# Attention over eight images: image 0's scores and exponentials by halves of its queries

## The edit

Image 0's queries are taken in two halves of 512. Once four of its maxima are placed, the first pair of tiles is made, exponentiated and summed for the first half of the queries (`score_half`, `exp_half`, `sum_half`), and later pairs follow; the second half follows by itself. The second half's chunks use `wide` and `tail`, a pair of banks that holds what were `attn` and `misc`. The order of image 0's and image 1's work on TensorE, ScalarE and GpSimd is rewritten accordingly: among others, image 1's second rounding of the queries (`round_q(1, 1, ...)`) stands behind four half exponentials, and `weigh_values(0, 6)` ahead of the projections of image 2. Images 1 to 7 are computed as before.

```diff
--- before.py
+++ after.py
@@ -98,8 +98,9 @@
 
         scores = [ps(f"scores{u}", [P, PIXELS]) for u in range(2)]
         wide = ps("wide", [P, PIXELS])
-        attn = ps("attn", [P, HALF])
-        misc = ps("misc", [P, HALF])
+        tail = ps("tail", [P, PIXELS])
+        attn = tail[:, 0:HALF]
+        misc = tail[:, HALF:PIXELS]
 
 
         consts_loaded = sem("consts_loaded")
@@ -179,6 +180,9 @@
         attn_copied = sem("attn_copied")
         outcome_staged = sem("outcome_staged")
         sum_done = sem("sum_done")
+        early_scores_made = sem("early_scores_made")
+        early_exp_done = sem("early_exp_done")
+        early_sum_done = sem("early_sum_done")
         last_sum_done = sem("last_sum_done")
         den_made = sem("den_made")
         den_turned = sem("den_turned")
@@ -299,6 +303,29 @@
                 nc.gpsimd.tensor_tensor(key_lo[s % RING][:, :], keyed[s % 2][:, :],
                                         key_hi[s % RING][:, :].bitcast(fp32), ALU.subtract).then_inc(key_lo_done, 1)
 
+            def split_first_q(x_half):
+                half = slice(x_half * HALF, (x_half + 1) * HALF)
+                pool.wait_ge(q_first_done, x_half + 1)
+                nc.gpsimd.tensor_tensor(q_lo[0][:, half], q_first[:, half], q_hi[0][:, half].bitcast(fp32),
+                                        ALU.subtract).then_inc(q_first_lo_done, 1)
+
+            def place_diagonal(j):
+                pool.wait_ge(max_done, j + 1)
+                nc.gpsimd.tensor_tensor(diag_max[:, j * P:(j + 1) * P], identity,
+                                        chunk_max[:, 0, j:j + 1].bitcast(fp32).to_broadcast([P, P]),
+                                        ALU.mult).then_inc(diag_done, 1)
+
+            def sum_half(x_half, i):
+                half = slice(x_half * HALF, (x_half + 1) * HALF)
+                ready, done = ((early_exp_done, early_sum_done), (exp_done, sum_done))[x_half]
+                pool.wait_ge(ready, i + 1)
+                if i == 1:
+                    so_far = probs[0]
+                else:
+                    pool.wait_ge(done, i - 1)
+                    so_far = prob_sum[0]
+                nc.gpsimd.tensor_tensor(prob_sum[0][:, half], so_far[:, half], probs[i][:, half], ALU.add).then_inc(done, 1)
+
             def sum_probs(b, i):
                 pool.wait_ge(exp_done, T * b + i + 1)
                 if i == 1:
@@ -318,27 +345,32 @@
             rstd_of(0)
             first_steps(0)
             rstd_of(1)
-            for x_half in range(2):
-                half = slice(x_half * HALF, (x_half + 1) * HALF)
-                pool.wait_ge(q_first_done, x_half + 1)
-                nc.gpsimd.tensor_tensor(q_lo[0][:, half], q_first[:, half], q_hi[0][:, half].bitcast(fp32),
-                                        ALU.subtract).then_inc(q_first_lo_done, 1)
+            split_first_q(0)
             split_keys(0)
-            for j in range(T - 1):
-                pool.wait_ge(max_done, j + 1)
-                nc.gpsimd.tensor_tensor(diag_max[:, j * P:(j + 1) * P], identity,
-                                        chunk_max[:, 0, j:j + 1].bitcast(fp32).to_broadcast([P, P]), ALU.mult).then_inc(diag_done, 1)
-                if j in (1, 3):
-                    steps_of_input(4 + j // 2)
+            for j in range(PAIRS):
+                place_diagonal(j)
+            split_first_q(1)
+            place_diagonal(PAIRS)
+            steps_of_input(4)
+            place_diagonal(PAIRS + 1)
+            sum_half(0, 1)
+            place_diagonal(PAIRS + 2)
             first_steps(1)
+            sum_half(0, 2)
+            sum_half(0, 3)
+            sum_half(0, 4)
+            sum_half(0, 5)
+            steps_of_input(5)
+            for i in range(1, PAIRS):
+                sum_half(1, i)
             steps_of_input(6)
+            rstd_of(2)
+            sum_half(0, 6)
+            sum_half(0, 7)
+            split_keys(1)
+            for i in range(PAIRS, T):
+                sum_half(1, i)
             steps_of_input(7)
-            for i in range(1, T):
-                sum_probs(0, i)
-                if i == 3:
-                    rstd_of(2)
-                if i == 4:
-                    split_keys(1)
             for b in range(1, LAST):
                 p, s = b + 1, b + 2
                 if b > 1:
@@ -459,8 +491,17 @@
                 if b > 0:
                     act.wait_ge(pv_done, T * (b - 1) + i + 1)
                     act.wait_ge(sum_done, SUMS * (b - 1) + max(i, 1))
+                if b == 1:
+                    act.wait_ge(early_sum_done, max(i, 1))
                 nc.scalar.activation(probs[i][:, :], scores[flip_of(b, i)][:, :], ACT.Exp,
                                      scale=SCALE).then_inc(exp_done, 1)
+
+            def exp_half(x_half, i):
+                half = slice(x_half * HALF, (x_half + 1) * HALF)
+                made, done = ((early_scores_made, early_exp_done), (scores_made, exp_done))[x_half]
+                act.wait_ge(made, i + 1)
+                nc.scalar.activation(probs[i][:, half], scores[flip_of(0, i)][:, half], ACT.Exp,
+                                     scale=SCALE).then_inc(done, 1)
 
             def copy_attn(b):
                 act.wait_ge(pv_done, T * b + T)
@@ -503,33 +544,40 @@
             gain_of(1)
             normalise(1)
             copy_values(0, misc[:, :])
+            copy_values_by_rows(1, scores[1][:, :])
             round_k(1)
             shift_first_key(1)
-            copy_values_by_rows(1, scores[1][:, :])
+            exp_half(0, 0)
+            exp_half(0, 1)
             sum_turned(2)
+            exp_half(0, 2)
+            exp_half(0, 3)
+            round_q(1, 0, attn[:, :])
             act.wait_ge(consts_loaded, DMA)
             act.wait_ge(max_done, T)
             nc.scalar.activation(diag_max[:, HALF + 3 * P:PIXELS], identity, ACT.Identity,
                                  scale=chunk_max[:, 0, T - 1:T].bitcast(fp32)).then_inc(last_diag_done, 1)
-            round_q(1, 0, attn[:, :])
+            exp_half(0, 4)
+            exp_half(0, 5)
+            exp_half(1, 0)
+            exp_half(1, 1)
             round_q(1, 1, misc[:, :])
-
-            exp_tile(0, 0)
-            exp_tile(0, 1)
+            exp_half(0, 6)
+            exp_half(0, 7)
+            sum_turned(3)
             round_keys(1)
-            sum_turned(3)
-            exp_tile(0, 2)
-            exp_tile(0, 3)
+            exp_half(1, 2)
+            exp_half(1, 3)
             sum_squares(2)
-            exp_tile(0, 4)
+            exp_half(1, 4)
             sum_squares(3)
-            exp_tile(0, 5)
+            exp_half(1, 5)
             gain_of(2)
             normalise(2)
             shift_first_key(2)
-            exp_tile(0, 6)
+            exp_half(1, 6)
             scale_steps(2)
-            exp_tile(0, 7)
+            exp_half(1, 7)
             round_keys(2)
             round_k(2)
             copy_values_by_rows(2, scores[0][:, :])
@@ -690,7 +738,7 @@
             add_eps(1, wide[:, HALF + 3:HALF + 4])
             dve.wait_ge(chunk_max_cleared, 1)
             for j in range(T):
-                reduce_chunk(0, j, wide if j % 2 else scores[0])
+                reduce_chunk(0, j, wide if j % 2 else (scores[0] if j < PAIRS else tail))
                 if j == 1:
                     dve.wait_ge(bias_out_made, 1)
                     nc.vector.scalar_tensor_tensor(bias_out[:, :], attn[:, P:P + 1], beta_col, bp_col,
@@ -701,9 +749,9 @@
 
             for j in range(1, T):
                 reduce_chunk(1, j, wide)
-                if j == 2:
+                if j == 1:
                     copy_means(0)
-                if j == 4:
+                if j == 3:
                     add_eps(2, misc[:, VAR_COL])
             turn_max(1)
             split_q(2, 0, scores[1][:, 0:HALF])
@@ -815,8 +863,10 @@
                 if not exists(p):
                     return
                 if j == 0:
+                    pe.wait_ge(q_hi_done, 2 * p + (1 if p == 1 else 2))
+                    pe.wait_ge(k_hi_done, p)
+                if p == 1 and j == PAIRS:
                     pe.wait_ge(q_hi_done, 2 * p + 2)
-                    pe.wait_ge(k_hi_done, p)
                 pe.wait_ge(max_done, T * p + j)
                 max_chunk(p, j, wide)
 
@@ -835,12 +885,31 @@
                 if final:
                     product.then_inc(scores_made, 1)
 
-            def subtract_first_max(i, h):
-                half = slice(h * HALF, (h + 1) * HALF)
-                product = nc.tensor.matmul(scores[flip_of(0, i)][:, half], guard[:, :], diag_max[:, half], start=False,
-                                           stop=True, skip_group_check=True)
-                if h == 1:
-                    product.then_inc(scores_made, 1)
+            def score_half(tt, x_half):
+                half = slice(x_half * HALF, (x_half + 1) * HALF)
```

(94 more changed lines are left out.)

## What the kernel has to compute

```python
xn = group_norm(x, gamma, beta)
xf = xn.reshape(B, N, C)            # B = 8, N = 1024, C = 64
q = xf @ wq + bq
k = xf @ wk + bk
v = xf @ wv + bv
attn = jnp.einsum('bnc,bmc->bnm', q, k) * scale
attn = jax.nn.softmax(attn, axis=-1)
out = jnp.einsum('bnm,bmc->bnc', attn, v)
out = out @ wp + bp
return (xf + out).reshape(B, H, W, C)
```

## Baseline

| | before |
|---|---|
| time, median of 3 runs | 180.33 us (180.21 to 180.49) |
| profiled execution, time | 180.42 us |
| profiled execution, span | 178.6 us |
| PE (TensorE matmul) busy | 169.1 us, 95% |
| POOL (GpSimd) busy | 143.4 us, 80% |
| DVE (VectorE) busy | 129.9 us, 73% |
| ACT (ScalarE) busy | 119.3 us, 67% |
| mean granted TensorE clock | 0.983 |

### Its profile

The page is one execution under the profiler, slowest core; times in us unless marked ns, Lnnn a source line. Parts: engine busy times, 40 slices in busy tenths (PEclk is TensorE's granted clock), DMA queues, the critical chain, the costliest instruction groups (busy, mean ns, idle before and its releaser), DMA issues.

```text
span 178.6 us, 3150 instructions
## 1 busy us (share of the span) xinstructions
PE 169.1 (95%) x1144; PEld 89.4 (50%) x1144; DVE 129.9 (73%) x206; ACT 119.3 (67%) x191; POOL 143.4 (80%) x87
## 2 busy tenths in 40 slices
PE   7979979999999999999999999999999999989980
PEld 7848645445465364545645555545543644424420
DVE  3289773568668776877787787788687767639994
ACT  3487394896879669894979397947795585047610
POOL 4149969699999999999999999999999999970000
PEclk9999987999999999999999999999999999999997
DMA  5910000000000201020102010010102010100302
GB/s 154 346 44 4 0 0 0 4 2 2 0 4 3 60 1 64 0 60 2 59 4 52 11 59 4 7 55 4 59 1 60 6 59 0 60 2 4 120 28 90
DMA packets 4207, 6.65 MB, mean 37 GB/s; under 512 B 696, under 2 KB 1376, under 8 KB 4192
## 3 DMA queue, kind: packets, MB, share of 16 engines
q1 hardware_dynamic: 4192, 6.45, 10.9%
HBM read 4.26 MB, written 2.13 MB: 36 GB/s over the span
## 4 chain that ended last, share of the span: by engine, by line
PE 80%; DVE 12%; issue 3%; ACT 2%; DMA 1%; SPq 0%; DVEq 0%; ACTq 0%
PE attn L887 26%; PE scores L832 25%; PE wide L810 12%; PE scores L907 4%; DVE chunk_max L605 4%; PE scores L789 4%; DVE prob_sum L655 3%; PE scores L796 3%; PE misc L895 2%; PE scores L810 1%; ACT q_hi L389 1%; DMA max_rows<-max_T 1%; ACT probs L462 1%; PE misc L803 1%; DVE y_out L766 1%
## 5 line engine op out<-in xcount | busy, mean ns | idle before, releaser
L311 POOL TENSOR_TENSOR prob_sum<-prob_sum,probs 128x1024 f32<-128x1024 f32 x42 | 100.0, 2380 | 4.5 <-ACT probs L462 0.2
L605 DVE TENSOR_REDUCE chunk_max<-wide 128x1 fp32r<-128x1024 f32 x60 | 73.4, 1223 | 29.5 <-PE wide L810 29.4
L462 ACT ACTIVATE probs<-scores 128x1024 f32<-128x1024 f32 x64 | 63.3, 1024 | 29.2 <-PE scores L832 28.8
L887 PE MATMUL attn<-probs,values 128*64 128x512 f32 x256 | 62.6, 607 | 0.0
L810 PE MATMUL wide<-k_hi,q_hi 64*128 64x512 f32 x120 | 29.0, 480 | 1.8 <-DVE chunk_max L605 1.2
L887 PEld LDWEIGHTS attn<-probs,values 128*64 128x64 f32 x256 | 15.5, 137 | 29.4 <-issue 27.5
L832 PE MATMUL scores<-q_hi,key_hi 64*128 64x512 f32 x128 | 27.5, 423 | 0.0
L832 PE MATMUL scores<-q_lo,key_hi 64*128 64x512 f32 x128 | 26.0, 399 | 0.0
L832 PE MATMUL scores<-q_hi,key_lo 64*128 64x512 f32 x128 | 25.9, 397 | 0.0
L810 PEld LDWEIGHTS wide<-k_hi,q_hi 64*128 64x128 f32 x120 | 11.4, 185 | 19.5 <-DVE chunk_max L605 15.6
L311 POOL TENSOR_TENSOR prob_sum<-probs 128x1024 f32<-128x1024 f32 x7 | 16.8, 2399 | 1.5 <-ACT probs L462 1.5
(11 more groups left out here) (118 smaller groups left out, 176.5 us busy)
## 6 DMA issues: line engine op xcount, KB each, us to landing
x_T<-in_x_turned_dram SPq DMA_DIRECT2D x8, 256.0 KB, 4.9
inv_all<-inverse_rows SPq DMA_DIRECT2D x14, 128.0 KB, 2.9
out_dram<-y_out SPq DMA_DIRECT2D x7, 256.0 KB, 2.0
out_dram<-y_out SPq DMA_DIRECT2D x2, 128.0 KB, 1.7
max_rows<-max_T SPq DMA_DIRECT2D x14, 4.0 KB
packed<-in_packed_dram SPq DMA_DIRECT2D x1, 192.0 KB, 4.3
packed<-in_packed_dram SPq DMA_DIRECT2D x1, 131.0 KB, 2.5
inverse_rows<-inv_T SPq DMA_DIRECT2D x7, 4.0 KB
```

Source lines behind the costliest of these rows:

```text
L311: nc.gpsimd.tensor_tensor(prob_sum[b % 2][:, :], so_far[:, :], probs[i][:, :], ALU.add).then_inc(sum_done, 1)
L462: nc.scalar.activation(probs[i][:, :], scores[flip_of(b, i)][:, :], ACT.Exp, scale=SCALE).then_inc(exp_done, 1)
L605: nc.vector.reduce_max(chunk_max[:, p, j:j + 1], made_in[:, :], AX.X).then_inc(max_done, 1)
L887: product = nc.tensor.matmul(attn[x_half * C:(x_half + 1) * C, :], values[b][:, t * C:(t + 1) * C], probs[i][:, x_half * HALF:(x_half + 1) ...
```

## Measured

Run time went up by 1.4%.

| | before | after |
|---|---|---|
| time, median | 180.31 us (180.21 to 180.49) | 184.17 us (181.92 to 188.89) |
| profiled execution, time and span | 180.42 us, 178.6 us | 182.27 us, 180.4 us |
| mean granted TensorE clock there | 0.983 | 0.999 |
| PE / DVE / ACT / POOL busy | 169.1 / 129.9 / 119.3 / 143.4 us | 168.7 / 129.9 / 119.5 / 144.6 us |

The other two took 181.92 and 182.27 us. The ratio of after to before is 1.014 (95% interval 1.008 to 1.020): slower, by about 1.8 us in the profiled pair.

The account below looks back on a forecast made before the run. It took the opening as bound by a loop between TensorE and VectorE, and TensorE as nearly always busy from image 1 on. The sum 2 - 1.5 + 1.0 = 1.5 us slower gave 181.8 us, between 180.1 and 183.0 us.

Parts of the forecast that it names:

- removed gaps: After image 1's late start: the two other banks and the earlier exponentials remove later gaps, worth perhaps 1.5 us.
- That a shift of the loop's opening reaches the end whole: From image 1 on TensorE is nearly always busy, so a shift of image 1's loop start should reach the end whole.
- The weighing ahead of the projections: Before image 2's projections on TensorE: a weighing of 1.01 us no longer fills the wait for the rounding, plus 1.0 us.
- The late split of image 1's queries: Second rounding stands behind four half exponentials, two needing the last diagonal; VectorE's split comes near 28 us, 2 us late.
- The way to the other side: Image 0's last diagonal as early as before, split hardly late, removed gaps outweigh 1.0 us: about 179.3 us; faster 0.20.

## Looking back

### Why the prediction was right, and where its steps were not

The forecast was slower, 181.8 us; the two comparable times are 181.92 and 182.27 us. Each of the three terms of its sum came near its size, but two of them had other causes than it gave, and that the sum came out is in part luck: most of what it took for removed gaps was a half clock in the one execution that it was read from.

Some words first. A chunk is 128 of an image's queries whose maxima VectorE reduces in one instruction, eight to an image, numbered 0 to 7. Marks are counted from the first of these reductions. The loop over the later images opens with the first chunk of image 2.

**The main cause.** The kernel is slower by 1.8 us in the profiled pair because that loop opens that much later, at 44.91 us in place of 43.08 us. Two orders of work make most of the delay. TensorE's weighing of tile 6 of image 0 now runs ahead of the projections of image 2, which costs 1.02 us (4.82 us from the last chunk of image 1's maxima to the opening of the loop, 3.80 us before). And ScalarE's queue is full just where the half tiles need it, which costs 0.91 us: with the rounding of the keys and two half exponentials moved out of the way, the last of image 1's maxima came 0.91 us earlier. With both undone the loop opened 2.10 us earlier and the kernel took 179.40 to 180.10 us, no difference from before that can be told (ratio 1.0014, 0.9974 to 1.0054). A third part of 0.87 us remains: image 1's chunk 1 comes 1.86 us late, and 0.99 us of that are made good by chunk 7. Against the three stands that the kernel before lost 1.36 us to a half clock in this stretch, and the changed one did not: 1.02 + 0.91 + 0.87 - 1.36 = 1.44 us, and 0.39 us more came from the loading ahead of all this.

**That a shift of the loop's opening reaches the end whole**: right. The opening moved by 1.83 us, and the span by 180.4 - 178.6 = 1.8 us. Of this 0.39 us lies ahead of the change, where the first reduction started at 11.96 us in place of 11.57 us; over the profiled executions at full clock there it varied from 11.37 to 11.96 us with nothing changed in its own work. The change's own part is 32.95 - 31.51 = 1.44 us.

**The weighing ahead of the projections, forecast at 1.0 us**: right, at 1.02 us in the traces. With this alone done in the kernel before, the same stretch took 4.83 us, and the time rose by 0.74% (0.26% to 1.22%). With it alone undone in the changed kernel, the stretch took 3.62 us. The amount of TensorE work is the same in either order; what changes is whether it fills the wait for ScalarE's rounding of the next queries. That wait is 1.15 us with the weighing ahead, and 0.28 us with it behind.

**The late split of image 1's queries, forecast at 2 us**: its size was right, its role wrong. Here ScalarE rounds the second half of the queries, VectorE forms the rest (the split), and only then reduces chunk 1; the split ended 1.86 us later (16.18 against 14.32 us), and the reduction of chunk 1 started 1.83 us later (16.09 against 14.26 us). But with the rounding put ahead of the four half exponentials, the split started 1.03 us earlier, chunk 1 came only 0.39 us earlier and chunk 3 0.17 us later, and the kernel still took 181.54 to 182.09 us. The step looked at one instruction's place in ScalarE's queue. What counted was the whole queue: it runs from 24.73 to 30.43 us without a pause, and TensorE's next scores, a weighing and then chunk 3 wait for its end. Only with that queue shortened does the chain of waits run over the split. Of the 0.87 us that then remain (27.76 us to the last chunk's reduction, against 26.89 us in the old order at full clock) the chain names the split as the limit; no run took it away there, so its share is not shown.

**The removed gaps, forecast at 1.5 us back**: the amount came, 1.41 us between the reductions of chunks 1 and 7 (12.58 against 13.99 us), but for another reason. In an execution of the old order in which the clock stayed at 1.00 the same stretch took 12.64 us. So 1.35 us of the 1.41 us are the clock's, and 0.06 us are left for the change. Gaps were removed all the same: with ScalarE's queue shortened the stretch took 11.65 us, 0.99 us less than the old order at full clock, and in the changed kernel the full queue took 0.93 us of this back. The step that failed is reading the old kernel's slow stretch as waits: its granted clock of 0.66 over 25 to 30 us stood in the profile and had no term in the sum, and neither had the queue. The Trainium skill, "TensorE: Matmul & The Clock Gate", section "What's actually happening", says that the gate knows two states, 1.2 and 2.4 GHz, and is set by how busy TensorE has been; the trace agrees on the states, with slices at 0.50 and 1.00, and the fall came after a slice in which TensorE was busy for 0.40 us of 1 us.

**The way to the other side, a last diagonal as early as before and a split hardly late**: it did not come about. ScalarE placed image 0's last maxima 12.47 us behind the first reduction, against 10.29 us before, and the split was late. The forecast put this case at 179.3 us; its own terms without the 2 us give 179.8 us (180.3 - 1.5 + 1.0).

**GpSimd**, which the chain of waits of the changed kernel names most between 21 and 44 us: its sums have no part in it. With them cut from 512 to 64 columns it was busy 133.3 us in place of 144.6 us, and the loop opened within 0.01 us of the same place.

**What stays open.** Why the clock fell in one execution and not in another of the same order isn't settled. TensorE was busy for 1.11 of the 2 us from 24 to 26 us in both. On the two chips of the experiments the kernel before took 180.28 to 180.54 us where its mean clock was 0.982 or 0.983, and 178.53 to 179.56 us where it was 0.994 to 0.998; no trace of it at the higher clock was kept. Against an execution of the second kind the change's own part, estimated from the marks, would be 2.80 us (1.44 + 1.36 us). How the two kinds mix on a chip moves every ratio to before, also the 1.0014 with both orders undone: against the second kind that kernel is still some 0.70 us late by the marks, which is open too.

### What to carry to other kernels

Work that fills an engine's wait comes free only behind the work that the wait depends on: here the rounding needs the projections, and the same weighing of 1.01 us, moved ahead of them, cost 1.02 us. When an in-order engine is given more and smaller pieces, look at how long its queue runs without a pause ahead of the piece that another engine waits for, and not at the place of one instruction. And before gaps are counted as gain, read the granted clock over that stretch: a slow stretch may be a half clock and no wait.

### What was not expected of the hardware

- Up to the last chunk of image 1's maxima, the same order of instructions ran at full clock in one execution and with about 3.4 us at half clock in another, and the difference was 1.36 us on the path, in a kernel whose mean granted clock hides it (0.983).
- Where a sequencer has run ahead to a later wait, the chain of waits can follow that wait: it led through GpSimd from 20.79 to 43.77 us, most of it sums, and cutting these by 11.3 us of work moved no mark by more than 0.01 us.
